# Weighted values in two 512-column matmuls, with a skewed order on all engines and weights laid out by step

## The chip, the cores and the metric

One core of a Trainium2 chip runs the whole program in one launch. The metric is device time in microseconds, the median of three runs. Five engines with their own instruction streams meet at semaphores: TensorE (PE) multiplies, VectorE (DVE), ScalarE (ACT) and GpSimd (POOL) work on tiles, SyncE (SP) issues most DMAs; PEld is TensorE's weight load.

## The reference, cut to what matters

Sixteen sequences of 128 tokens (width 256) pass a gated cross-attention block with a parallel feed-forward, then a mixture of 8 experts with a shared expert.

```python
xn = layer_norm(layernorm(x), ln_g, ln_b);  cn = layer_norm(context, cln_g, cln_b)
q = (xn @ Wq)          # 16 heads of 64
k, v = split(cn @ Wkv) # one head of 64 for all 16 query heads
out = softmax(q k^T / 8) v @ Wo + (silu(gate) * h) @ Wff2     # h, gate = split(xn @ Wff1)
x = x + tanh(g_xattn) * out
f = layernorm(x)
y = sum over top 2 of 8 experts of weight * (silu(f @ up + up_b) @ down + down_b)
x = x + tanh(g_ffn) * (y + silu(f @ sh_up + b) @ sh_down + b)
```

## The kernel before, in words

Every matrix is held as a high and a low part, and a product is three matmuls: high by high, high by low, low by high (`matmul3`, L1610 to L1612). A part that is copied to its high form ("hi") is an ACT copy; the low form ("lo") is a subtraction, on DVE or POOL, of the high form from the full value.

The 2048 tokens go in 8 groups of two sequences (256 tokens); a group has 8 steps, and one step takes four heads of one sequence and one block of the feed-forward. Group 0 (in which the weights are also split into parts) and group 7 are written out apart, groups 1 to 6 are a loop on each engine. What belongs to step s:

- PE scores (6 matmuls of 256 columns), then the hidden block (12), both by `matmul3`
- DVE maximum over each head's row (L1211), ACT four exponentials with their sums (L863), DVE reciprocal (L1261), POOL multiplication of the probabilities by it (L652)
- PE transposes of the four heads' probabilities into `t_ps` (L1788), ACT high part (L826), DVE low part (L1268)
- PE weighted values, `attend`: four matmuls with the high probabilities (L1693) and two with the low (L1696), into one half of the bank `pv_ps`; ACT high part of the attended values (L820), DVE low part (L1163)
- PE output projection, `project`: four matmuls with the high part (L1705), two with the low (L1709)
- for the hidden block: ACT tanh (L843), DVE gating, ACT high part (L834), POOL low part (L661), PE second feed-forward matmul (L1798, L1803)

The order on each engine is written out by hand, step by step, with waits on semaphores. Before, PE's iteration s holds the scores of s, the hidden block of s with the attend of s-2 in its middle, the transposes of s-1, the second feed-forward of s-1 and the projection of s-2. Fill-in work is tied to steps by tables: `PARK_STEPS` (four steps in which a quarter of a routed expert's matrix is split, ACT then POOL L681, to be parked in DRAM), a `send` of token rows to their expert slots in each of the steps 0 to 3 (POOL L644, an indirect DMA), the inverse roots of the layer norms at step 2 (POOL L624), the routing on DVE (the maximum over experts, ranks, slot numbers) in steps 5 to 8 and behind the last step. `MIX_MID` is the order in which three banks rotate among hidden blocks (FF0 to FF7), queries (QP0 to QP3), transposed layer norms (TXx, TXc, X1T), logits (GL), keys (K) and values (V).

Behind group 7 come the residual, the last routing and sends, the shared expert, tables on DVE, and a loop over 39 tiles of expert work (scatter-add into the output, L776). During group 7 SP stores padding rows (L536 to L542), then loads six parked experts (L546), into the memory that the attention weights held.

Of the kernel before, what the change touches and what calls it, by code (L numbers as in the profile page):

```python
# [32 lines left out]
NU = 8  # L33
NFF = FF // P
EPS = 1e-5
LN_STEPS = 9
POW_STEP = 5
WO_T = H * DH // P
# [4 lines left out]
MIX_MID = ["FF0", "QP2", "FF1", "FF2", "QP3", "FF3", "FF4", "X1T", "FF5", "GL", "TXc", "FF6", "FF7",  # L43
           "TXx"] + NEXT
# [36 lines left out]
PARK_STEPS = (2, 4, 5, 7)  # L81
# [34 lines left out]
def program(nc, x, ctx_in, g_xattn, g_ffn, ln_g, ln_b, cln_g, cln_b, Wq, Wkv, Wo, Wff1, Wff2,  # L116
            gate_w, up_w, up_b, down_w, down_b, sh_up_w, sh_up_b, sh_down_w, sh_down_b, out):
    stack = ExitStack()
    with stack:
# [3 lines left out]
        def sem(name):  # L123
# [7 lines left out]
        odd_h = [sb("odd_h_h", [P, KT, P], F32R), sb("odd_h_l", [P, KT, P], F32R)]  # L131
        wf1_t = weights[:, 4096:12288].rearrange("p (a k n) -> p a k n", a=2, k=KT)
        wf1 = [wf1_t[:, 0], wf1_t[:, 1]]
        wf2, wo = [[weights[:, at + 2048 * a:at + 2048 * (a + 1)].rearrange("p (k n) -> p k n", n=D) for a in range(2)]
                   for at in (12288, 16384)]
# [29 lines left out]
        vv = [sb("vv_h", [P, 2, 3 * DH], F32R), sb("vv_l", [P, 2, 3 * DH], F32R)]  # L165
# [14 lines left out]
        minus_half = sb("minus_half", [P, 6])  # L180
        rt = sb("rt", [P, 6])
# [95 lines left out]
        attended = pv_ps[:, 0:GT].rearrange("p (m n) -> p m n", m=2)  # L277
# [48 lines left out]
        pv_filled = sem("pv_filled")  # L326
        oh_done = sem("oh_done")
# [78 lines left out]
        def chunk_split(n):  # L406
# [5 lines left out]
            if c.startswith("ff1"):  # L412
                w = [t.rearrange("p k (h n) -> p (k h) n", h=2)[:, :, 256 * i:256 * i + 256] for t in wf1]
                return src.rearrange("p (k n) -> p k n", k=4), w[0], w[1]
# [57 lines left out]
        def _(sp):  # L472
# [76 lines left out]
            sp.wait_ge(mix_filled, mix_index(f"FF{NU - 1}", NG - 1, False, True) + 1)  # L549
            for e in range(PARK_FROM, 5):  # L550
                load_parked(e)
            sp.wait_ge(ff2_done, NG * NU)
            load_parked(5)
# [7 lines left out]
            load_parked(7)  # L561
# [27 lines left out]
        def _(pool):  # L589
# [42 lines left out]
            def expert_lo(c):  # L632

                src, dst = expert_split(c)
                pool.wait_ge(ring_hi_done, c + 1)
                for m in range(2):
                    for k in range(KT):
                        done = pool.tensor_tensor(dst[:, 2 * m + 1, k], src[:, m, k], dst[:, 2 * m, k].bitcast(F32),
                                                  ALU.subtract)
                done.then_inc(ring_ready, 1)  # L640
# [9 lines left out]

# [355 lines left out]
        def _(dve):  # L1006
# [165 lines left out]
            def iteration(g, first=False, last=False):  # L1172
# [14 lines left out]
                def hidden_values(s):  # L1187
# [6 lines left out]
                    if s == 1:  # L1194
                        small_steps(1)
# [783 lines left out]
```

## Time and profile before

| | before |
|---|---|
| median of 3 runs | 525.68 us (524.4 to 526.67) |
| the profiled execution | 525.86 us |
| its span on the core | 523.8 us |
| mean granted clock | 0.986 |
| PE busy | 494.2 us (94%) in 3998 instructions |
| DVE busy | 387.3 us (74%) |
| ACT busy | 327.5 us (63%) |
| POOL busy | 304.7 us (58%) |

The span runs from the first to the last instruction on the core; the profiled execution's own time has 2.06 us more around it. Busy time counts an instruction from start to end, and matmuls overlap in the array, so PE's share is no measure of its speed; the spacing of its starts is.

### The profile page before, as it was taken

The page shows a single profiled execution, that of the slowest core. Times are in us where ns is not written, and L with a number is a line of the kernel's source. Part 1 is how long each engine was busy: PE and PEld are TensorE (multiplying, and loading weights), DVE is VectorE, ACT ScalarE, POOL GpSimd, SP SyncE. Part 2 cuts the span into 40 slices and gives each one's busy share as a digit, 9 for nine tenths or more (in the row PEclk, how much of TensorE's full clock was granted, in tenths as well). Part 3 has the DMA queues.
Part 4 walks back from the last instruction along what each step waited for, and adds up shares of the span by engine and source line. Part 5 has one row for each costly group of instructions (what it writes and reads, how often), then busy time and mean ns, then how long its engine had stood idle before and what let it go on. Part 6 is the DMA issues. An engine that isn't in the chain of part 4 may idle for free.

```text
span 523.8 us, 13807 instructions
## 1 busy us (share of the span) xinstructions
PE 494.2 (94%) x3998; PEld 480.6 (92%) x3998; DVE 387.3 (74%) x1184; ACT 327.5 (63%) x1093; POOL 304.7 (58%) x349
## 2 busy tenths in 40 slices
PE   6989999999999999999999999999999989999970
PEld 5889999999999999999999999999997879999970
DVE  6667777788777778867887777687667698888860
ACT  2867656756665767576566656675676716767750
POOL 6688637445643855274456437553784444688883
PEclk9989999999999999999999999999999999999995
DMA  7920200021003000300210030004298985778863
GB/s 227 302 88 12 91 13 23 32 83 61 21 20 120 32 31 5 126 25 28 84 58 21 20 120 33 11 16 156 92 345 283 412 307 144 135 135 143 146 74 40
DMA packets 40470, 53.86 MB, mean 103 GB/s; under 512 B 4598, under 2 KB 34219, under 8 KB 39403
## 3 DMA queue, kind: packets, MB, share of 16 engines
q1 hardware_dynamic: 32400, 41.49, 24.1%
q0 software_dynamic: 8000, 11.86, 11.4%
q8 instruction: 18, 0.29, 0.2%
q14 instruction: 26, 0.20, 0.1%
q10 hardware_dynamic: 26, 0.01, 0.0%
HBM read 28.15 MB, written 25.21 MB: 102 GB/s over the span
## 4 chain that ended last, share of the span: by engine, by line
PE 62%; DMA 11%; DVE 11%; issue 6%; POOL 4%; ACT 3%; POOLq 1%; ACTq 0%; DVEq 0%
PE bank L1610 12%; PE bank L1611 11%; PE bank L1612 11%; DMA out_x<-norm_probs,th 9%; PE bank L1693 5%; PE bank L1705 4%; PE bank L1798 4%; PE bank L1788 4%; PE bank L1709 3%; PE bank L1696 3%; PE bank L1803 2%; DVE norm_probs L1048 2%; PE bank L1625 2%; DMA slot_rows<-spare,routing 1%; DVE nmax L1211 1%
## 5 line engine op out<-in xcount | busy, mean ns | idle before, releaser
L652 POOL TENSOR_TENSOR norm_probs<-norm_probs,rden 128x512 f32<-128x512 f32 x64 | 66.7, 1043 | 99.4 <-DVE rden L1261 99.0
L1610 PE MATMUL bank<-acts,weights 128*128 128x256 f32 x384 | 109.5, 285 | 0.0
L1611 PE MATMUL bank<-acts,weights 128*128 128x256 f32 x384 | 108.2, 282 | 0.0
L1612 PE MATMUL bank<-acts,weights 128*128 128x256 f32 x384 | 107.8, 281 | 0.0
L863 ACT ACTIVATE norm_probs<-bank,nmax 128x128 f32<-128x128 f32 x256 | 90.6, 370 | 15.9 <-DVE nmax L1211 15.4
L661 POOL TENSOR_TENSOR acts<-uf,acts 128x256 fp32r<-128x256 f32 x64 | 48.4, 757 | 56.5 <-ACT acts L834 56.4
L776 POOL DMA_INDIRECT out_x<-norm_probs,th x39 | 60.7, 1557 | 22.0 <-DMA out_x<-norm_probs,th 12.3
L1610 PEld LDWEIGHTS bank<-acts,weights 128*128 128x128 f32 x384 | 72.8, 190 | 0.1
L1612 PEld LDWEIGHTS bank<-acts,weights 128*128 128x128 f32 x384 | 72.7, 189 | 0.0
L1611 PEld LDWEIGHTS bank<-acts,weights 128*128 128x128 f32 x384 | 72.5, 189 | 0.0
L834 ACT ACTIVATE acts<-uf 128x256 fp32r<-128x256 f32 x64 | 26.8, 418 | 60.9 <-DVE uf L1201 60.7
L1268 DVE TENSOR_TENSOR acts<-bank,acts 128x512 fp32r<-128x512 f32 x64 | 43.9, 686 | 20.8 <-ACT acts L826 20.7
L863 ACT ACTIVATION_READ_ACCUMULATOR norm_probs<-bank,nmax 128x1 f32 x256 | 53.2, 208 | 0.0
L820 ACT ACTIVATE acts<-bank 128x256 fp32r<-128x256 f32 x64 | 24.5, 382 | 36.3 <-PE bank L1696 36.1
L1798 PE MATMUL bank<-weights,acts 128*128 128x256 f32 x256 | 46.5, 303 | 0.3 <-ACT acts L834 0.3
L1211 DVE TENSOR_REDUCE nmax<-bank 128x4 f32<-128x512 f32 x64 | 43.7, 683 | 2.7 <-PE bank L1612 2.2
L1163 DVE TENSOR_TENSOR acts<-bank,acts 128x256 fp32r<-128x256 f32 x64 | 26.9, 420 | 25.1 <-ACT acts L820 24.8
L644 POOL DMA_INDIRECT slot_rows<-spare,routing x36 | 37.4, 1038 | 12.5 <-issue 6.4
L1705 PE MATMUL bank<-weights,acts 128*128 128x256 f32 x256 | 41.1, 282 | 0.0
L826 ACT ACTIVATE acts<-bank 128x512 fp32r<-128x512 f32 x64 | 38.9, 608 | 2.8 <-PE bank L1788 2.0
L1788 PE MATMUL bank<-ident,norm_probs 128*128 128x128 f32 x256 | 38.5, 273 | 0.1
L1612 PE MATMUL bank<-kz_l,q_t 128*128 128x256 f32 x128 | 36.3, 284 | 0.0
(253 smaller groups left out, 1534.6 us busy)
## 6 DMA issues: line engine op xcount, KB each, us to landing
parked<-stage SPq DMA_DIRECT2D x12, 512.0 KB, 3.5
weights<-parked SPq DMA_DIRECT2D x6, 1024.0 KB, 9.9
slot_rows<-tf SPq DMA_DIRECT2D x8, 680.0 KB, 6.8
spare<-slot_rows SPq DMA_DIRECT2D x39, 136.0 KB, 3.3
xs<-in_x SPq DMA_DIRECT2D x8, 256.0 KB, 3.4
ct<-in_ctx SPq DMA_DIRECT2D x8, 256.0 KB, 2.7
stage<-in_L_ffn_up_w SPq DMA_DIRECT2D x8, 256.0 KB, 2.7
stage<-in_L_ffn_down_w SPq DMA_DIRECT2D x8, 256.0 KB, 3.0
```

The costliest lines, as they stand in the source:

```text
L652: pool.tensor_tensor(pr[:, s % 2], pr[:, s % 2], rden[:, s % 2, :].unsqueeze(2).broadcast_to((P, 4, P)), ALU.mult).then_inc(probs_ready, 1)
L661: pool.tensor_tensor(uT[1][:, s % 2, :], uf[:, :], uT[0][:, s % 2, :].bitcast(F32), ALU.subtract).then_inc(u_ready, 1)
L776: pool.indirect_dma_start(out_rows, bass.IndirectOffsetOnAxis(ap=meta[:, t, 0:1].bitcast(I32), axis=0), ys[:, at:at + D], None, compute_op ...
L863: done = act.activation(pr[:, s % 2, h, :], sc_ps[s % 2][:, h * P:(h + 1) * P], ACT.Exp, bias=nmax[:, s % 2, h:h + 1], accum_out=den[:, s ...
L1211: dve.tensor_reduce(nmax[:, s % 2, :], halves(sc_ps[s % 2], 4), AX.X, ALU.max, negate=True).then_inc(nmax_done, 1)
L1268: dve.tensor_tensor(pT[1][:, :], t_ps[:, :], pT[0][:, :].bitcast(F32), ALU.subtract).then_inc(pT_ready, 1)
L1610: pe.matmul(ps, wts[1], mov[0], start=first, stop=False, skip_group_check=True)
L1611: pe.matmul(ps, wts[0], mov[0], start=False, stop=False, skip_group_check=True)
L1612: return pe.matmul(ps, wts[0], mov[1], start=False, stop=last, skip_group_check=True)
L1705: pe.matmul(at, oT[0][:, m, :], w[:, 2 * (s // 2) + m, :], start=False, stop=False, skip_group_check=True)
L1788: done = pe.transpose(t_ps[:, h * P:(h + 1) * P], pr[:, (s - 1) % 2, h, :], ident[:, :])
L1798: pe.matmul(out_ps[:, b * D:(b + 1) * D], uT[0][:, (s - 1) % 2, b * P:(b + 1) * P], w[:, s - 1, :], start=s == 1 and b == 0 and n == 0, st ...
```

## The change

Six parts.

1. *Weighted values.* The value tiles `vv_h` and `vv_l` become one tile with zeros, high and low part side by side. One 512-column matmul multiplies [high | low] by the high probabilities of all four heads, a second adds [zero | high] by the low ones, into the whole bank `pv_ps`. The upper 64 rows then hold the small terms: ACT copies them (`attended_small`), DVE adds them to the main rows (`attended_sum`), ACT makes the high part from the sum, and POOL, no longer DVE, the low part.
2. *Order.* All engines' iterations are skewed: PE transposes the probabilities of s-1 before the hidden block of s, attends behind it, and projects s-2 between the two attend matmuls.
3. *Fill-in work.* `PARK_STEPS` goes from (2, 4, 5, 7) to (0, 1, 5, 6); the sends go two in step 0, one in step 1 and one in step 3; routing on DVE, the keys, the turned activations and `MIX_MID` move by a step or less.
4. *Layer norms.* Their application moves from DVE (subtract, multiply) to ACT (scale and bias), with one more small DVE step for the bias.
5. *Weights* of the feed-forward are laid out by step, those of the second feed-forward and the projection by row.
6. *Parked experts* are loaded on SP as soon as single steps of the last group are over, in another sequence.

```diff
-MIX_MID = ["FF0", "QP2", "FF1", "FF2", "QP3", "FF3", "FF4", "X1T", "FF5", "GL", "TXc", "FF6", "FF7",
-           "TXx"] + NEXT
+SEND_STEPS = {0: (0, 1), 1: (2,), 3: (3,)}
+MIX_MID = ["FF0", "QP2", "FF1", "FF2", "QP3", "FF3", "X1T", "FF4", "FF5", "GL", "TXc", "FF6", "TXx", "FF7"] + NEXT
-PARK_STEPS = (2, 4, 5, 7)
+PARK_STEPS = (0, 1, 5, 6)
...
-        vv = [sb("vv_h", [P, 2, 3 * DH], F32R), sb("vv_l", [P, 2, 3 * DH], F32R)]
+        vv = sb("vv", [P, 2, 3 * DH], F32R)
+        zero_hi, hi_lo = [[vv[:, b, DH * i:DH * i + P] for b in range(2)] for i in range(2)]
...
+            load_parked(2)
+            sp.wait_ge(ff2_done, NG * NU - 4)
+            load_parked(5)
+            sp.wait_ge(wo_done, NG * NU - 4)
+            load_parked(7)
...
+            def attended_lo(u):
+                pool.wait_ge(oh_done, u + 1)
+                pool.tensor_tensor(oT[1][:, :, :], o_sum[:, :, :], oT[0][:, :, :].bitcast(F32), ALU.subtract
+                                   ).then_inc(o_ready, 1)
...
+            def attended_small(u, very_first):
+                act.wait_ge(pv_filled, u + 1)
...
+                act.activation(o_small, pv_ps[DH:P, :], ACT.Copy).then_inc(small_copied, 1)
...
+            def attended_sum(u, very_first):
+                dve.wait_ge(small_copied, u + 1)
...
+                for a in range(2):
+                    done = dve.tensor_tensor(o_sum[DH * a:DH * a + DH, :, :], o_main[:, :, a, :], o_added[:, :, a, :], ALU.add)
+                done.then_inc(o_summed, 1)
...
-                for n, (w, a) in enumerate(((1, 0), (1, 1), (0, 0), (0, 1))):
-                    pe.matmul(attended, v[w][a], heads[0][:, :, a, :], start=n == 0, stop=False, skip_group_check=True)
+            def attend_high(u, s, very_first):
...
+                pe.matmul(pv_ps[:, :], hi_lo[s % 2], pT[0], start=True, stop=False, skip_group_check=True)
+            def attend_low(u, s):
+                pe.wait_ge(pT_ready, u + 1)
+                pe.matmul(pv_ps[:, :], zero_hi[s % 2], pT[1], start=False, stop=True, skip_group_check=True
+                          ).then_inc(pv_filled, 1)
```

PE's iteration s of the new kernel is, in its order: second feed-forward high of s-2, scores of s, second feed-forward low of s-2, transposes of s-1, hidden block of s, attend high of s-1, project high of s-2, attend low of s-1, project low of s-2 (step 8 has no scores and no hidden block, but the values' transposes).

GpSimd at the start of a middle group, steps 0 to 2, before; L652 is the multiplication of the probabilities, L661 the low part of the hidden block, L644 a send, L624 the inverse roots.

```order
L652 TENSOR_TENSOR norm_probs<-norm_probs,rden 128x512 [waits rden_done]
L661 TENSOR_TENSOR acts<-uf,acts 128x256 [waits uh_done]
L666 REGISTER_ALU [waits row_copied,slots_done]
L644 DMA slot_rows<-spare,routing 18816x272 [waits token_done]
L651 REGISTER_ALU
L652 TENSOR_TENSOR norm_probs<-norm_probs,rden 128x512 [waits rden_done]
L661 TENSOR_TENSOR acts<-uf,acts 128x256 [waits uh_done]
L644 DMA slot_rows<-spare,routing 18816x272
```

The same place now; L696 is the multiplication, L664 the hidden low part, L669 a send, L693 the parking split, L658 the attended low part and L637 the inverse roots.

```order
L696 TENSOR_TENSOR norm_probs<-norm_probs,rden 128x512 [waits rden_done]
L702 REGISTER_ALU [waits row_copied,slots_done]
L669 DMA slot_rows<-spare,routing 18816x272 [waits token_done]
L669 DMA slot_rows<-spare,routing 18816x272
L664 TENSOR_TENSOR acts<-uf,acts 128x256 [waits uh_done]
L692 ISA
L693 TENSOR_TENSOR stage<-stage 128x256 [waits park_hi]
L695 REGISTER_ALU
L696 TENSOR_TENSOR norm_probs<-norm_probs,rden 128x512 [waits rden_done]
L669 DMA slot_rows<-spare,routing 18816x272
L664 TENSOR_TENSOR acts<-uf,acts 128x256 [waits uh_done]
L658 TENSOR_TENSOR acts<-o_sum,acts 128x256 [waits oh_done]
```

Between the first two multiplications stood one send and one low part; now two sends, one low part and one parking split stand there.

PE at the end of a step in the loop, before: the six matmuls of the weighted values, with half a hidden block ahead and half behind.

```order
L1693 MATMUL bank<-acts,vv_l 128x256 [waits pTh_done,o_ready]
L1693 MATMUL bank<-acts,vv_l 128x256
L1693 MATMUL bank<-acts,vv_h 128x256 x2
L1696 MATMUL bank<-acts,vv_h 128x256 [waits pT_ready]
L1696 MATMUL bank<-acts,vv_h 128x256
L1610 MATMUL bank<-acts,weights 128x256
```

The same now, behind a hidden block; L1768 and L1775 are the projection of the step before, L1821 the second feed-forward.

```order
L1755 MATMUL bank<-acts,vv 128x512 [waits pTh_done,o_summed]
L1768 MATMUL bank<-weights,acts 128x256 [waits oh_done]
L1768 MATMUL bank<-weights,acts 128x256 x3
L1760 MATMUL bank<-acts,vv 128x512 [waits pT_ready]
L1775 MATMUL bank<-weights,acts 128x256 [waits o_ready]
L1775 MATMUL bank<-weights,acts 128x256
L1821 MATMUL bank<-weights,acts 128x256 [waits uh_done]
```

Six matmuls of 256 columns have become two of 512, and the projection has moved between them.

ScalarE in one step, before: hidden high part, attended high part, four exponentials, the probabilities' high part, tanh.

```order
L834 ACTIVATE acts<-uf 128x256 [waits ff2_done,mix_freed]
L820 ACTIVATE acts<-bank 128x256 [waits wo_done,pv_filled]
L857 REGISTER_ALU
L863 ACTIVATE norm_probs,den<-bank,nmax 128x128 [waits pT_filled,nmax_done]
L863 ACTIVATE norm_probs,den<-bank,nmax 128x128 x3
L826 ACTIVATE acts<-bank 128x512 [waits pv_filled,pT_filled]
L840 REGISTER_ALU
L843 ACTIVATE th<-bank 128x256 [waits u1_done,mix_filled]
```

One step now: L863 is the probabilities' high part, L857 the attended high part, L922 the exponentials, L851 the copy of the small rows.

```order
L882 ACTIVATE acts<-uf 128x256 [waits ff2_done,mix_freed]
L863 ACTIVATE acts<-bank 128x512 [waits pv_filled,pT_filled]
L857 ACTIVATE acts<-o_sum 128x256 [waits wo_done,o_summed]
L916 REGISTER_ALU
L922 ACTIVATE norm_probs,den<-bank,nmax 128x128 [waits pT_filled,nmax_done]
L922 ACTIVATE norm_probs,den<-bank,nmax 128x128 x3
L888 REGISTER_ALU
L891 ACTIVATE th<-bank 128x256 [waits u1_done,mix_filled]
L851 ACTIVATE odd_t<-bank 64x512 [waits o_summed,pv_filled]
```

The probabilities' high part of the step before has moved from behind the exponentials to ahead of them.

## Rows read from the trace of the kernel before

**Rows 1.** The page, chain by engine (part 4) and DMA issues (part 6).

```profile
PE 62%; DMA 11%; DVE 11%; issue 6%; POOL 4%; ACT 3%; POOLq 1%; ACTq 0%; DVEq 0%
...
weights<-parked SPq DMA_DIRECT2D x6, 1024.0 KB, 9.9
```

**Rows 2.** Windows: length, busy PE, PEld, DVE, ACT, POOL, clock, DMA, GB/s.

```profile
356.96:401.94 44.98, 43.79 (x356) 42.20 (x355) 31.70 (x96) 28.96 (x105) 29.41 (x51) 1.00 0.62 199
204.30:252.20 47.90, 47.57 (x399) 47.11 (x399) 36.77 (x115) 31.01 (x115) 25.36 (x28) 1.00 0.14 50
```

**Rows 3.** Timeline of PE: start, duration, what; first and last of two stretches.

```profile
210.12 0.28 PE L1610 MATMUL bank<-acts,weights 128*128 128x256 f32 x1
...
212.49 0.28 PE L1612 MATMUL bank<-acts,weights 128*128 128x256 f32 x1
...
403.24 0.40 PE L1610 MATMUL bank<-xmT_t,weights 128*128 128x512 f32 x1
...
405.34 0.40 PE L1610 MATMUL bank<-xmT_t,weights 128*128 128x512 f32 x1
```

**Rows 4.** The chain that ended last: start, time on the chain, what.

```profile
219.21 0.44 PE bank L1788 x4
...
431.50 0.38 PE bank L1610
```

**Rows 5.** Timeline of one step in a middle group, four engines.

```profile
238.56 0.38 ACT L820 ACTIVATE acts<-bank 128x256 fp32r<-128x256 f32 x1 [0.67 <-PE bank L1696]
...
238.84 0.36 ACT L863 ACTIVATE norm_probs<-bank,nmax 128x128 f32<-128x128 f32 x1
...
239.77 0.60 PE L1788 MATMUL bank<-ident,norm_probs 128*128 128x128 f32 x4
...
240.37 0.18 DVE L1261 RECIPROCAL rden<-den 128x4 f32<-128x4 f32 x1 [0.33 <-ACT norm_probs L863]
240.41 0.60 ACT L826 ACTIVATE acts<-bank 128x512 fp32r<-128x512 f32 x1
...
240.63 1.04 POOL L652 TENSOR_TENSOR norm_probs<-norm_probs,rden 128x512 f32<-128x512 f32 x1 [1.22 <-DVE rden L1261]
...
240.90 0.38 ACT L843 ACTIVATE th<-bank 128x256 f32<-128x256 f32 x1
```

**Rows 6.** Groups by line and shape: busy us and mean ns, then idle before.

```profile
L1211 DVE TENSOR_REDUCE nmax<-bank 128x4 f32<-128x512 f32 x64 | 43.7, 683 | 2.7 <-PE bank L1612 2.2
...
L1163 DVE TENSOR_TENSOR acts<-bank,acts 128x256 fp32r<-128x256 f32 x64 | 26.9, 420 | 25.1 <-ACT acts L820 24.8
...
L624 POOL TENSOR_TENSOR ry<-var,minus_half 128x6 f32<-128x6 f32 x6 | 8.2, 1360 | 0.0
```

**Rows 7.** Timeline of GpSimd: a send and what follows.

```profile
219.88 1.00 POOL L644 DMA_INDIRECT slot_rows<-spare,routing  x1 [0.16 <-issue]
220.91 1.05 POOL L652 TENSOR_TENSOR norm_probs<-norm_probs,rden 128x512 f32<-128x512 f32 x1
```

**Rows 8.** Timeline of DVE and POOL around a two-column subtraction.

```profile
389.78 2.81 POOL L638 TENSOR_TENSOR weights<-stage,weights 128x256 fp32r<-128x256 f32 x4
...
390.20 2.42 DVE L1331 TENSOR_TENSOR routing<-routing 128x2 f32<-128x2 f32 x1
```

**Rows 9.** Timeline of GpSimd in group 0: the first and last multiplication.

```profile
23.86 1.04 POOL L652 TENSOR_TENSOR norm_probs<-norm_probs,rden 128x512 f32<-128x512 f32 x1 [0.46 <-DVE rden L1261]
...
60.98 1.04 POOL L652 TENSOR_TENSOR norm_probs<-norm_probs,rden 128x512 f32<-128x512 f32 x1 [0.65 <-DVE rden L1261]
```

**Rows 10.** Timeline of PE and DVE: end of group 7, and the residual.

```profile
401.55 0.40 PE L1696 MATMUL bank<-acts,vv_h 128*128 128x256 f32 x2
...
404.22 0.74 DVE L1404 SCALAR_TENSOR_TENSOR xs<-bank,gates,xs 128x512 f32<-128x512 f32 x1
```

**Rows 11.** Timeline of SP's issues in group 7.

```profile
376.16 12.64 SPq L536 DMA_DIRECT2D slot_rows<-tf  x8
...
398.89 2.65 SPq L546 DMA_DIRECT2D weights<-parked  x5
```

More of the change, by code:

```diff
@@ L1649, in values @@
                     done = pe.transpose(b[:, i * P:(i + 1) * P], kvT[:, i * P:(i + 1) * P], ident[:, :])
+                if g is not None and not first:
+                    done = count_choices(b[:, GT:], g - 1)
                 done.then_inc(mix_filled, 1)
@@ new lines, in ff2_low, with probs_T @@
+                def ff2_low(s):
+                    u = g * NU + s
+                    pe.wait_ge(u_ready, u + 1)
+                    for b in range(2):
+                        done = pe.matmul(out_ps[:, b * D:(b + 1) * D], uT[1][:, s % 2, b * P:(b + 1) * P],
+                                         wf2[0][:, s, :], start=False, stop=False, skip_group_check=True)
+                    done.then_inc(ff2_done, 1)
+                def probs_T(s):
+                    u = g * NU + s
+                    pe.wait_ge(probs_ready, u + 1)
+                    if not (first and s == 0):
+                        pe.wait_ge(pT_ready, u)
+                    for h in range(4):
+                        done = pe.transpose(t_ps[:, h * P:(h + 1) * P], pr[:, s % 2, h, :], ident[:, :])
+                    done.then_inc(pT_filled, 1)
@@ L1762, in iteration @@
                         scores(s)
[L1763 to L1766 removed]
+                    if s == 0:
+                        queries(2, g, first, last, g)
+                    if s == 2:
+                        queries(3, g, first, last, g)
                     if s == 5 and not first:
@@ L1806, in iteration @@
-                    if 2 <= s <= NU:
-                        chunk([5, 9][(s - 2) // 4])
-                        project(u - 2, s - 2, False)
-                    if s == NU - 1 and not last:
-                        norm_T("TXx", g, first, last, g + 1)
-                attend(g * NU + (NU - 1), NU - 1, False)
+                    if s == NU and not last:
+                        values(g, first, last, g + 1)
+                    if s >= 1:
+                        attend_high(u - 1, s - 1, first and s == 1)
@@ L1812, in iteration @@
+                    if s == NU - 1 and not last:
+                        keys(g, first, last, g + 1)
+                    if s >= 2:
+                        project_low(u - 2, s - 2, False)
+                if not last:
+                    queries(0, g, first, last, g + 1)
+                    queries(1, g, first, last, g + 1)
+                ff2_high(NU - 1)
+                ff2_low(NU - 1)
                 if last:
                     return
-                values(g, first, last, g + 1)
```

465 lines of the change are left out of this document (241 added, 224 removed).

## The prediction, made before the changed kernel was run

> **What bounds the kernel now.** I read the shares of the chain that ended last first [rows 1]: TensorE carries 62% of it, DMA and VectorE 11% each. The windows then split the span [rows 2]: one middle group lasts 47.9 us (399 matmuls, PE busy 47.57 of it), while VectorE, ScalarE and GpSimd are busy 36.77, 31.01 and 25.36 us. A busy PE says little by itself, so I read the spacing of its starts [rows 3]: twenty 256-column steps take 2.37 us, 0.1185 each; nine 512-column steps 2.10 us, 0.233 each. Four transposes take 0.44 [rows 4]. A group has 348 matmuls of 256 columns, 46 transposes and 5 small ones: 41.2 + 5.0 + 0.55 = 46.8 us. Of the remaining 1.1 us, 0.33 shows as idle PE, the rest is fragments. So inside the groups TensorE's rate is the bound and there is almost no stall to win.
>
> **The matmuls removed.** Each step issues six 256-column matmuls for weighted values and afterwards two of 512: 6 x 0.1185 - 2 x 0.233 = 0.245 us, 1.96 per group, 15.7 in all. The trace prices the new shape directly, on another operand [rows 3].
> The Trainium skill, "TensorE: Matmul & The Clock Gate", section "Back-to-back issue gap", gives about 131 ns for 512 columns in a stream of load-and-multiply pairs. By it the two would cost 0.26 us and the saving would be 0.45 per step, 28.7 in all; the trace's 233 ns disagrees, and the row decides.
>
> **What the skew puts in a loop.** In the new order TensorE transposes the probabilities of step s-1 ahead of the hidden layer of step s, and ScalarE copies them and the attended values of s-2 ahead of the exponentials of s. That closes one loop per step, which the rows of one step price [rows 5]: transposes 0.60 + 0.04 to the copy (239.77 to 240.41), copy 0.49 to the next start (240.90), attended copy 0.28 (238.56 to 238.84), exponentials 1.53 (238.84 to 240.37), reciprocal 0.26 (to 240.63), multiplication 1.04, about 0.05 back: 4.29 us. An ordinary step's matmuls are 30 x 0.1185 + 0.47 + 0.44 = 4.47. It fits, by 0.18. Three places in a group don't fit.
>
> *Steps 0 and 1.* scores(0) to a finished multiplication: six matmuls 0.71, the last one's 0.28 less its spacing 0.16, maximum 0.68 [rows 6], exponentials 1.53, 0.26, 1.04, and twice 0.05 between engines: 4.48. TensorE reaches the transposes after 36 matmuls, 4.27: 0.25 us idle, rounded up. GpSimd then has, ahead of the next multiplication, two sends (1.00 and the 0.16 ahead of it, with 0.03 behind: 1.19 each [rows 7]), the hidden low part and a parking part (0.70 each, a fourth of the 2.81 in [rows 8]) and its own 1.04: 4.8 us. TensorE between the two transposes has 0.44 + 24 x 0.1185 + 0.47 = 3.75. Idle: 1.05. Together **+1.3**; before, one send stood there and the transposes came behind the hidden block, so nothing waited.
>
> *Step 2.* One send, two low parts, the inverse roots 1.36 [rows 6], a parking part and the multiplication: 5.7 us, against 5.88 of matmuls (this step has 12 of queries more). The roots also wait for the variance, which VectorE now computes behind the low part of the probabilities; bounds 0 and 0.65 (VectorE's low part at 0.68 late), **+0.15** taken, near the low end, as GpSimd has the send and both low parts to do in that time.
>
> *Step 8.* After the last exponentials ScalarE has three 512-wide and three 256-wide copies (tanh, the turned x, the small half, the keys', the hidden high part), 3 x 0.49 + 3 x 0.28 = 2.3 us, before it may copy the last probabilities; these are there after 0.26 + 1.04 + 0.05 + 0.64 = 2.0. So the copy is 0.3 late, and attend_high comes 0.3 + 0.64 + 0.65 = 1.6 after the transposes start, with about 1.0 of matmuls in between: 0.6. Behind it the last low parts cost some 0.25 more. **+0.85**, bounds 0.6 and 1.3.
>
> The 0.33 of idle PE goes, as it stands at VectorE's normalizations, which move to ScalarE. New copies and sums: attended_small is priced by the 512-column copy at 0.49, attended_sum by twice 0.42 [rows 6], the low part on GpSimd by 0.70. They lie beside the matmuls, since projection follows a step later. Without that cover, projection would wait for the chain of the four, 0.49 + 0.84 + 0.28 + 0.70 = 2.3 us per step. Sum of a middle group: -1.96 - 0.33 + 1.3 + 0.15 + 0.85 = **0.0**, bounds -0.4 and +1.1; six of them: **0**.
>
> **Group 0** is GpSimd's: from its first to its last multiplication it runs 23.86 to 62.02 [rows 9]. It now does, without a gap, 8 multiplications (8.3), 6 weight splits at 2.8 (16.8), 13 low parts at 0.70 (9.1), and the roots and one 512-wide subtraction (2.2 together, by 1.04 and below 1.36): 36.4 us, ending at 60.3. **-1.7.**
>
> **Group 7 and the drain.** From 356.96 to its last attend at 401.55 [rows 10] the kernel takes 44.6 us, 1.2 of it idle PE [rows 2]. Afterwards 44.6 - 1.96 - 1.66 (14 matmuls that now stand behind the last attend) - 1.2 + new stalls of 2.1 (0.25 + 0.35 at steps 0 and 1, without parking; 0.85 at step 8; 0.65 taken for weight parts ahead of a multiplication) = 41.9, so -2.7. But the path from there to the residual becomes matmul 0.39, copy 0.6, sum 0.84 and then 2.2 of routing on VectorE, 4.0 against 2.67 (401.55 to 404.22): +1.3. **-1.4.**
>
> **Parked experts.** SP issues the pad stores from 376.16 and first reaches a parked load at 398.89 [rows 11]; by then most steps of group 7 are over, so the earlier wait points move nothing. The five are issued by 401.54 and land in 9.9 us [rows 1]; the tile loop starts at 431.50 [rows 4]. **0**, covered by 20 us; without the cover it would be one load's 10 us. The pads' issue hides the edit. The weight layout changes only addresses: 0.
>
> Sum: 0 - 1.7 - 1.4 = -3.1 on the profiled execution's 525.86 (span 523.8 and 2.06 around it; median of the runs 525.68): **522.7 us**.
>
> **Rivals.**
> *A: the skew covers more.* If steps 2 and 8 do not stall, because ScalarE's small copies fall into gaps that my starts do not show, each group falls by 1.0: 7.0 more, 515.7. For it: ScalarE is idle 16.9 of 47.9 us [rows 2]. Against it: the stall of steps 0 and 1 is made of instruction times alone. With no stall at all (another 1.3 per group) it would be 507.
>
> *B: the step loop is the bound, and it ends slower.* GpSimd takes 64 more SBUF instructions of 0.70 us. VectorE's subtraction on two columns at 390.20 took 2.42 us while GpSimd ran 2.81 from 389.78 [rows 8]: a VectorE instruction that reads only SBUF stood until GpSimd was done. In steps 6 and 7 five such routing instructions stand ahead of the next maximum. If they lose 0.8 us there, and the loop of 4.29 comes 0.2 beyond TensorE's 4.47 in one more step, a group gains 1.0: 7.0 over seven groups, 529.7. It decides from a loss of 0.18 per step.
> The Trainium skill, "SBUF — State Buffer", section "SBUF: two separate sides", says that VectorE and GpSimd share one pair of ports as an exclusive lock for a whole instruction. By that rule, the trace agrees: the 2.42 us end where GpSimd's 2.81 end.
>
> *C: 512 columns cost far less than here.* At a spacing near the 256-column one, 0.13, a step would save 0.2 us more, 13 in all: about 510. Nothing in the rows speaks for it.
>
> **How the numbers follow.** The forecast's case 0.50, A 0.25, B 0.23, C 0.02. Half a per cent (2.6 us) is about what a measurement of this kernel can tell from no change. The forecast's own range, from the bounds of a middle group (-0.4 and +1.1), is 519 to 530; a little under half of it is faster by over 0.5%. Faster: 0.25 + 0.02 + 0.22 = 0.49; same 0.27; slower 0.23 + 0.01 = 0.24. Eight in ten lie between 512 and 531: the low end reaches from A toward no stall at all, the high end past B.
>
> **What would show it.** In the profile after: attend as two 512-column lines of 64 at a spacing of 0.233; middle groups of 47.5 to 48.5 us at a granted clock of 1.00; TensorE idle before the transposes' line behind GpSimd's multiplication, largest in step 1 and about 1 us; GpSimd busy near 31 us per group, ScalarE near 37; parked loads issued at the end of the pads, not in step 3. Wrong it would be if groups come out below 47 us, if the second transposes do not wait for GpSimd, or if the time from the residual to the end is not the 119.6 us of before (404.22 to 523.8).

## The result and the profile after

| | before | after |
|---|---|---|
| median (4 runs each, same chip) | 526.17 us (524.4 to 527.88) | 548.82 us (547.89 to 549.73) |
| ratio, 95% interval | | 1.0431, 1.0405 to 1.0457 |
| span of the profiled execution | 523.8 us | 546.9 us |

The change is slower by 4.3%, outside the range. In all ratios here one execution is left out, e8's at 560.87 us, which ran in a slower state at a lower granted clock (0.953) than the others of that kernel. Taking the first scores of each group as marks, the 23.1 us of span lie so: up to group 1 2.3 us (69.59 to 71.90), the six middle groups 17.6 us (287.37 to 304.93), group 7 up to the residual 2.0 us (47.26 to 49.31), the tail 1.2 us.

The chain by engine in the profile after, which answers to [rows 1]:

```profile
issue 24%; PE 20%; POOL 17%; ACT 15%; DVE 10%; DMA 10%; POOLq 2%; ACTq 1%; DVEq 0%
```

TensorE fell from 62% to 20%; the chain now runs through all engines. Windows of the profile after, columns as in [rows 2]: group 0, a middle group, and a stretch inside group 0.

```profile
19.99:71.90 51.91, 45.92 (x343) 42.77 (x342) 38.87 (x91) 40.78 (x126) 42.89 (x58) 0.97 0.26 82
...
224.55:275.35 50.80, 47.35 (x369) 44.40 (x368) 41.55 (x118) 39.02 (x129) 30.80 (x36) 1.00 0.14 47
...
42.00:44.70 2.70, 2.70 (x14) 2.70 (x14) 2.62 (x6) 1.76 (x3) 2.70 (x4) 0.50 0.00 0
```

A middle group takes 50.80 us instead of 47.9, with four matmuls fewer in each of its eight steps. VectorE is busy 41.55 us instead of 36.77. In group 0 the granted clock is 0.50 for a while, the lower of its two levels (1.2 of 2.4 GHz). That is not new: the kernel before has such a stretch in its group 0 too.

```profile
28.30:31.30 3.00, 2.91 (x14) 2.91 (x15) 1.82 (x9) 0.53 (x2) 3.00 (x5) 0.51 0.01 3
```

TensorE in that middle group, from its timeline: every matmul with over 0.2 us of idle time ahead of it, with the idle time and its releaser in brackets, and two attend matmuls in a row (231.15 and 231.39).

```profile
229.25 0.66 PE L1840 MATMUL bank<-ident,norm_probs 128*128 128x128 f32 x4 [0.29 <-POOL norm_probs L696]
...
231.15 0.40 PE L1755 MATMUL bank<-acts,vv 128*128 128x512 f32 x1
231.39 0.43 PE L1760 MATMUL bank<-acts,vv 128*128 128x512 f32 x1
...
234.14 0.66 PE L1840 MATMUL bank<-ident,norm_probs 128*128 128x128 f32 x4 [0.90 <-POOL norm_probs L696]
...
242.70 0.47 PE L1755 MATMUL bank<-acts,vv 128*128 128x512 f32 x1 [0.50 <-ACT acts L863]
...
263.87 0.47 PE L1755 MATMUL bank<-acts,vv 128*128 128x512 f32 x1 [0.64 <-ACT acts L863]
...
265.18 0.50 PE L1760 MATMUL bank<-acts,vv 128*128 128x512 f32 x1 [0.33 <-DVE acts L1295]
...
268.73 0.28 PE L1745 MATMUL bank<-gate_t 128*128 128x24 f32 x1 [0.29 <-DVE gate_t L1414]
...
269.61 0.47 PE L1755 MATMUL bank<-acts,vv 128*128 128x512 f32 x1 [0.38 <-ACT acts L863]
```

The spacing of the new matmul is 0.24, as priced. The first two waits are those of steps 0 and 1. Of the others four are behind the probabilities, whose high part ScalarE copies and whose low part VectorE then subtracts, and one behind the routing's gates. The idle time is counted from the end of the matmul ahead, 0.28 us after its start, while in a run of matmuls the next one starts after 0.1185; so a stall costs about 0.16 more than its idle time. Measured as spacing beyond the usual one, the waits are 0.45, 1.05, 0.66, 0.80, 0.53, 0.47 and 0.51, with 0.27 ahead of the transposes of step 7: 4.7 us per group.

What ScalarE waited for ahead of 242.70: timeline of GpSimd, VectorE and ScalarE in steps 2 and 3.

```profile
237.01 1.36 POOL L637 TENSOR_TENSOR ry<-var,minus_half 128x6 f32<-128x6 f32 x1 [0.30 <-DVE var L1097]
238.36 0.72 POOL L693 TENSOR_TENSOR stage<-stage 128x256 fp32r<-128x256 f32 x1
238.40 0.70 DVE L1099 TENSOR_TENSOR rt<-ry 128x6 f32<-128x6 f32 x1
239.05 1.03 POOL L696 TENSOR_TENSOR norm_probs<-norm_probs,rden 128x512 f32<-128x512 f32 x1
239.14 0.97 DVE L1101 SCALAR_TENSOR_TENSOR rt<-rt,var 128x6 f32<-128x6 f32 x1
240.34 0.17 DVE L1105 SCALAR_TENSOR_TENSOR shift<-moments,ry 128x6 f32<-128x6 f32 x1
240.54 0.20 ACT L903 ACTIVATE gates_in<-gates 128x1 f32<-128x1 f32 x1 [0.73 <-DVE shift L1105]
240.68 1.10 ACT L869 ACTIVATE norm_probs<-xs,shift,ry 128x256 f32 x2
```

Two VectorE instructions on six columns take 0.70 and 0.97 us, each ending just as a GpSimd instruction that began ahead of it ends; the bias (L1105), with GpSimd idle, takes 0.17. ScalarE stands at the normalization until they are done, with the copies that TensorE needs queued behind it. Now two routing instructions, with two other groups of VectorE's, by line in a middle group: first before (columns as in [rows 6])

```profile
L1048 DVE TENSOR_SCALAR norm_probs<-xs,moments,ry 128x256 f32 x4 | 2.8, 734 | 0.0
...
L1035 DVE TENSOR_SCALAR var<-moments 128x2 f32<-128x2 f32 x3 | 0.9, 352 | 0.0
...
L1349 DVE TENSOR_TENSOR gate_t<-routing 128x16 fp32r<-128x16 f32 x1 | 0.2, 165 | 0.0
L1331 DVE TENSOR_TENSOR routing<-routing 128x2 f32<-128x2 f32 x1 | 0.2, 163 | 0.0
```

and after:

```profile
L1396 DVE TENSOR_TENSOR routing<-routing 128x2 f32<-128x2 f32 x1 | 1.2, 1206 | 0.0
L1414 DVE TENSOR_TENSOR gate_t<-routing 128x16 fp32r<-128x16 f32 x1 | 1.2, 1204 | 0.0
```

Before, these two took 0.16 in the middle groups, but VectorE was held there too: two of the four normalizations (L1048) took 0.75 and 1.37 us beside GpSimd's low parts (249.76 and 250.43) where the other two took 0.41, and one variance (L1035) took 0.74 instead of 0.16. In the new order the normalizations are ScalarE's, and each of the two routing instructions stands beside one of GpSimd's turned low parts. ScalarE's exponential of the routing then waits for the held subtraction, and the copy of the probabilities that TensorE needs (L863) stands behind it:

```profile
262.60 0.20 ACT L975 ACTIVATE routing<-routing 128x2 f32<-128x2 f32 x1 [1.41 <-DVE routing L1396]
262.71 0.40 ACT L882 ACTIVATE acts<-uf 128x256 fp32r<-128x256 f32 x1
263.13 0.60 ACT L863 ACTIVATE acts<-bank 128x512 fp32r<-128x512 f32 x1
```

So the mechanism is that of rival B. By the Trainium skill ("SBUF — State Buffer", "SBUF: two separate sides") the shared ports are held for a whole instruction; these rows, each held by one GpSimd instruction, agree.

### The profile page after: what moved, and what is told of

The parts are those of the page before. It is cut to its first block, busy times and chain, and to the rows that moved or that the text cites. A ratio compares the mean times of both kernels' runs of the same rounds, so it can differ in the third digit from the quotient of the medians.

```text
span 546.9 us, 13638 instructions
## 1 busy us (share of the span) xinstructions
PE 491.3 (90%) x3742; PEld 459.1 (84%) x3742; DVE 421.6 (77%) x1215; ACT 387.4 (71%) x1206; POOL 348.9 (64%) x413
## 4 chain that ended last, share of the span: by engine, by line
issue 24%; PE 20%; POOL 17%; ACT 15%; DVE 10%; DMA 10%; POOLq 2%; ACTq 1%; DVEq 0%
DMA out_x<-norm_probs,th 8%; ACT norm_probs L922 5%; POOL slot_rows L669 3%; PE bank L1675 3%; PE bank L1677 3%; PE bank L1676 3%; POOL norm_probs L696 2%; POOL acts L658 2%; POOL acts L664 2%; PE bank L1768 2%; POOL ry L637 2%; PE bank L1840 2%; DVE rt L1099 2%; ACT acts L863 2%; POOL weights L630 2%
## 5 line engine op out<-in xcount | busy, mean ns | idle before, releaser
L922 ACT ACTIVATE norm_probs<-bank,nmax 128x128 f32<-128x128 f32 x256 | 90.1, 368 | 22.5 <-DVE nmax L1277 22.5
L696 POOL TENSOR_TENSOR norm_probs<-norm_probs,rden 128x512 f32<-128x512 f32 x64 | 66.5, 1039 | 59.3 <-DVE rden L1312 59.2
L664 POOL TENSOR_TENSOR acts<-uf,acts 128x256 fp32r<-128x256 f32 x64 | 47.2, 738 | 40.4 <-ACT acts L882 39.9
L658 POOL TENSOR_TENSOR acts<-o_sum,acts 128x256 fp32r<-128x256 f32 x64 | 47.1, 736 | 29.9 <-ACT acts L857 29.3
L1229 DVE TENSOR_TENSOR o_sum<-bank,odd_t 64x256 f32<-64x256 f32 x128 | 52.7, 412 | 5.7 <-ACT odd_t L851 4.7
L922 ACT ACTIVATION_READ_ACCUMULATOR norm_probs<-bank,nmax 128x1 f32 x256 | 53.2, 208 | 0.0
L851 ACT ACTIVATE odd_t<-bank 64x512 fp32r<-64x512 f32 x64 | 38.1, 596 | 19.6 <-PE bank L1760 18.3
L863 ACT ACTIVATE acts<-bank 128x512 fp32r<-128x512 f32 x64 | 38.0, 594 | 19.6 <-PE bank L1840 19.1
L1840 PE MATMUL bank<-ident,norm_probs 128*128 128x128 f32 x256 | 40.5, 281 | 10.6 <-POOL norm_probs L696 9.8
L669 POOL DMA_INDIRECT slot_rows<-spare,routing x36 | 37.7, 1048 | 14.0 <-issue 7.6
L1768 PE MATMUL bank<-weights,acts 128*128 128x256 f32 x256 | 42.6, 288 | 0.3 <-ACT acts L857 0.3
L1840 PEld LDWEIGHTS bank<-ident,norm_probs 128*128 128x128 f32 x256 | 28.5, 142 | 16.1 <-POOL norm_probs L696 15.5
L1821 PE MATMUL bank<-weights,acts 128*128 128x256 f32 x256 | 41.3, 283 | 0.0
```

The costliest lines, as they stand in the source:

```text
L658: pool.tensor_tensor(oT[1][:, :, :], o_sum[:, :, :], oT[0][:, :, :].bitcast(F32), ALU.subtract).then_inc(o_ready, 1)
L664: pool.tensor_tensor(uT[1][:, s % 2, :], uf[:, :], uT[0][:, s % 2, :].bitcast(F32), ALU.subtract).then_inc(u_ready, 1)
L669: pool.indirect_dma_start(slot_rows[:, :], bass.IndirectOffsetOnAxis(ap=slot[:, k:k + 1], axis=0), rows[:, k // 2, :], None).then_inc(rout ...
L696: pool.tensor_tensor(pr[:, s % 2], pr[:, s % 2], rden[:, s % 2, :].unsqueeze(2).broadcast_to((P, 4, P)), ALU.mult).then_inc(probs_ready, 1)
L922: done = act.activation(pr[:, s % 2, h, :], sc_ps[s % 2][:, h * P:(h + 1) * P], ACT.Exp, bias=nmax[:, s % 2, h:h + 1], accum_out=den[:, s ...
L1229: done = dve.tensor_tensor(o_sum[DH * a:DH * a + DH, :, :], o_main[:, :, a, :], o_added[:, :, a, :], ALU.add)
```

## The experiments

All times are medians against the kernel before on the same chip (526.1 to 527.1 us). "Group" is one middle group at granted clock 1.00: 47.9 before, 50.80 after. Two rows are exceptions: e8 has no such group (four of its six took 52.1 us at 0.97; the row is one of the two at 0.94, shown below), and e9's row is one of two, while its other four took 51.6 at 0.97.

| run | median us | ratio, 95% interval | group us |
|---|---|---|---|
| e1 norm behind probs | 552.83 | 1.0471 (1.0417 to 1.0526) | 51.10 |
| e2 exp behind tanh | 547.08 | 1.0413 (1.0363 to 1.0463) | 50.72 |
| e3 both | 551.53 | 1.0478 (1.0449 to 1.0508) | 51.0 |
| m1 two matmuls only | 517.29 | 0.9818 (0.9792 to 0.9845) | 46.76 |
| e4 GpSimd light start | 543.27 | 1.0326 (1.0288 to 1.0364) | 50.06 |
| e5 routing behind sum | 545.06 | 1.0361 (1.0313 to 1.0410) | 50.12 |
| e6 three edits | 541.44 | 1.0262 (1.0210 to 1.0313) | 49.32 |
| e7 norms on VectorE | 552.58 | 1.0501 (1.0453 to 1.0549) | 51.30 |
| e8 sum ahead of bias | 554.52 | 1.0501 (1.0456 to 1.0545) | 53.64 |
| e9 routing later | 552.93 | 1.0486 (1.0441 to 1.0531) | 50.48 |
| s1 parked as before | 548.49 | 1.0388 (1.0348 to 1.0429) | 50.83 |
| f1 GpSimd waits | 538.27 | 1.0212 (1.0147 to 1.0277) | 49.02 |
| f2 all edits | 531.22 | 1.0092 (1.0059 to 1.0125) | 48.10 |
| n1 attended low, one column | 543.62 | 1.0324 (1.0271 to 1.0378) | 50.70 |
| b1 extra GpSimd, before | 536.38 | 1.0182 (1.0129 to 1.0235) | 49.33 |
| f3 group ends | 532.02 | 1.0092 (1.0058 to 1.0127) | 47.82 |

**First theory: two waits at the head of ScalarE's stream.** e1 and e2 move one instruction each down its stream, e3 both:

```diff
 if s >= 1: hidden_high(s - 1); probs_hi(u - 1)
 if s >= 2: attended_hi(u - 2)
+if s == 3: act.wait_ge(ln_step, ...); normalized(x_tiles(g - 1), ...)   # e1: was ahead of hidden_high
 ... exponentials, tanh
+if s == 7: second_exp(g - 1)                                            # e2: was ahead of hidden_high
```

> One part undone: in step 3 ScalarE's normalization of the residual rows, with its wait for VectorE's bias, stands behind the two copies (hidden high part, probabilities' high part) and not ahead of them. Theory (a wait at the head of ScalarE's stream): the idle TensorE ahead of the high attend of step 2 (0.66 us in each of six middle groups, 2.48 in group 0, 1.10 in group 7, 7.5 in all) goes, and the kernel comes to 541 to 543 us. Rival (the engines together carry too much per step, and the wait only shows where it surfaces): the same time is lost at the next place, and it stays above 546.

> The other wait: in step 7 ScalarE's exponential of the routing stands behind the tanh of the step, and not ahead of the hidden high part and the probabilities' high part. Theory: the idle TensorE ahead of the two attend matmuls of step 6 (0.80 + 0.53 us per middle group) and of the transposes of step 7 (0.27) goes: 1.4 to 1.6 per group, 9 in all, 539 to 541 us. Rival (load per step): above 546.

> Both edits. Theory: they add up, 16 us, 532 to 534; what is left over the kernel before is the stall of steps 0 and 1 and of step 8. Rival (load per step): the two overlap and it stays above 540.

The theory fell. e2's group is as long as after (50.72), e1's and e3's are 0.3 and 0.2 us longer. In e1 the wait ahead of 242.70 is gone, but the exponentials of step 3 now come late and TensorE waits 0.33 at the next transposes, at one place after another. The wait was released by a chain further up, and moving one waiter only moves where it surfaces.

**The matmuls by themselves.** m1 puts two 512-column matmuls into the kernel before, without the sum they need:

```diff
-four 256-column matmuls with pT[0], two with pT[1], into attended
+pe.matmul(pv_ps[:, :], v[1][0], pT[0][:, :], start=True, ...)
+pe.matmul(pv_ps[:, :], v[0][0], pT[1][:, :], start=False, stop=True, ...)
```

> The kernel before with two 512-column matmuls in place of the six, and nothing else of the change; the sum of the upper and lower rows is left out, so the attended values are not the reference's and the copies that the sum needs are missing. Theory (spacing of the rows: 0.245 us saved per step, in the seven groups that TensorE bounds): 13 to 15 us less than before, 511 to 513. Rival 1 (512 columns cost as two of 256 plus a gap, nothing saved): within 3 us of before. Rival 2 (0.131 us per 512 columns): 24 to 28 us less, below 503.

It saves 9 us; its group, by the window

```profile
210.50:257.26 46.76, 45.95 (x369) 44.36 (x368) 37.41 (x114) 31.11 (x115) 25.29 (x28) 1.00 0.15 51
```

is 1.2 us shorter, not 1.96. The starts of the scores show 0.23 to 0.26 in each of steps 3 to 6, as priced, 0.11 in step 2, and only 0.12 of the 0.73 that the three attends from step 7 on should give: there TensorE now waits 0.66 us ahead of a low projection for VectorE's attended low part (0.37 before) and 0.15 for the low probabilities.

```profile
248.34 0.50 PE L1706 MATMUL bank<-weights,acts 128*128 128x256 f32 x2 [0.66 <-DVE acts L1163]
```

So the price was right, and about 0.8 us of the gain per group turned into waits of another engine's chain.

**Second theory: serial stretches.** e4 lightens GpSimd at the group's start, e5 moves VectorE's routing behind the sum, e6 does both (and e2's edit, and two key copies later), e7 puts the normalizations back on VectorE.

```diff
-SEND_STEPS = {0: (0, 1), 1: (2,), 3: (3,)}
+SEND_STEPS = {0: (0,), 1: (1,), 2: (2,), 3: (3,)}     # e4; parking splits on GpSimd in steps 3, 4, 6, 7
 # e5, VectorE:
+attended_sum(u - 1)
 best_experts(g - 1); ...                              # was ahead of attended_sum
```

> GpSimd's queue at a group's start is lightened: one send in each of steps 0 to 3 (instead of two, one, none, one), and the parking splits go to GpSimd's steps 3, 4, 6 and 7 instead of 1, 2, 6 and 7; ScalarE's halves stay. Theory now (serial stretches: GpSimd's queue from the first send to the inverse roots releases VectorE's bias, which releases ScalarE, which releases TensorE, so that each edit further down only shifts the loss): the idle TensorE ahead of the transposes of steps 0 and 1 (0.45 + 1.05 us) and ahead of the high attend of step 2 (0.66) goes, 2.1 us per middle group and some more in group 7, 12 to 14 in all, 535 to 537 us. Rival (every step is full on ScalarE and VectorE, so the loss moves on): above 544.

> VectorE's routing instructions of steps 6 and 7 (the two-column subtraction that takes 1.21 us beside GpSimd's turned low part, and the 16-column sum that takes 1.20) stand behind the attended sum of the step instead of ahead of it, and ScalarE's routing exponential behind the tanh. Theory: the blocked instruction no longer holds up the sum and the next maximum; of the 1.9 us of idle TensorE in steps 7 and 8 some 1.0 goes, 7 in all, 540 to 543 us. Rival (full steps): above 546.

> Both of these edits, and ScalarE's two key copies of step 7 behind the last probabilities' and attended copies of step 8. Theory: the parts add, 3.2 us or more per middle group, 525 to 530 us, near the kernel before. Rival (full steps): above 538.

> One part of the change undone: the three normalizations of a group are on VectorE again (subtract and multiply), behind the hidden values of steps 2, 4 and 6, so ScalarE loses 3.3 us per group and its wait for the bias, and VectorE gains 2.2. Theory (serial stretches; from step 5 to 8 the chain runs through ScalarE and VectorE): ScalarE's stretch shortens by 1.1 and VectorE's lengthens by 0.73 in the same place, 0 to 1 us less per group, 541 to 549. Rival (VectorE is the fuller of the two, so the move to ScalarE was worth its price): slower, above 551.

e4 gave back 0.74 us per group: the 1.05 of step 1 fell to 0.23, but the wait ahead of the high attend stayed (0.82 instead of 0.66), since the roots then wait 0.81 us for VectorE's variance (0.30 after, in the row at 237.01). e5 gave 0.68, as the subtraction fell from 1.21 to 0.35. e6 adds them up (49.32), but by its median it falls short, and two of its groups take 1.5 us more, with a stretch at half clock behind a wait of 1.12 that all six have. e7 is slower: VectorE is busy 43.71 us there; ScalarE was the better place for the normalizations.

**Third theory: the blocked instruction.** e8 lifts both holders of step 2's wait at once, as the second theory asks; e9 adds the routing of steps 7 and 8.

```diff
 if s == 2:                                            # e8, VectorE
+    attended_sum(u - 1)                               # was behind small_steps(5)
     small_steps(5)                                    # e8 has e1's order on ScalarE too
```

> The kernel of the three edits, and step 2 and 3 reordered: VectorE's attended sum stands ahead of the steps that follow GpSimd's inverse roots, and ScalarE's normalization of the residual rows behind the hidden, probabilities' and attended copies. Either edit alone would leave the other wait in front. Theory (the stretch GpSimd, VectorE's bias, ScalarE holds TensorE at the high attend of step 2): its 0.80 us of idle TensorE goes in six middle groups, with 0.9 to 2 us in groups 0 and 7: 534 to 537 us. Rival (full steps, the loss moves on as it did when ScalarE's block alone was moved): above 540.

> That kernel, and in steps 7 and 8 the routing later: VectorE's subtraction and index search stand ahead of the reciprocal of step 7 and no longer behind the sum of step 6, ScalarE's routing exponential behind the small copy, and TensorE's three counting matmuls behind the last projection of step 8 and not ahead of the last attend. Theory: of the idle TensorE in steps 7 and 8 (0.75 ahead of the low attend of step 6, 0.29, and 1.12 ahead of the counting) 1.3 to 1.8 us go per group, and the stretches at half clock behind the 1.12 with them: 523 to 528 us, at or below the kernel before. Rival (full steps): above 533.

Both came out slower than the changed kernel. VectorE, GpSimd and TensorE in one group of e8, from the timeline of the execution that took 560.87 us:

```profile
246.58 0.75 POOL L665 TENSOR_TENSOR acts<-uf,acts 128x256 fp32r<-128x256 f32 x1
246.65 2.08 DVE L1113 SCALAR_TENSOR_TENSOR shift<-moments,ry 128x6 f32<-128x6 f32 x1
247.27 0.75 POOL L659 TENSOR_TENSOR acts<-o_sum,acts 128x256 fp32r<-128x256 f32 x1
247.97 0.73 POOL L694 TENSOR_TENSOR stage<-stage 128x256 fp32r<-128x256 f32 x1
...
249.98 0.50 PE L1769 MATMUL bank<-acts,vv 128*128 128x512 f32 x1 [1.79 <-DVE acts L1303]
```

and the windows of that group and of the 4 us behind the wait:

```profile
230.79:284.43 53.64, 49.93 (x369) 47.48 (x368) 41.60 (x119) 39.05 (x129) 30.72 (x36) 0.94 0.13 45
250.00:252.00 2.00, 2.00 (x10) 1.96 (x11) 1.02 (x3) 1.98 (x10) 0.33 (x1) 0.61 0.00 0
252.00:254.00 2.00, 2.00 (x12) 2.00 (x12) 1.43 (x5) 1.27 (x4) 1.83 (x3) 0.53 0.01 4
```

The bias on six columns stood 2.08 us, through three GpSimd instructions in a row, with the maximum and the low part of the probabilities behind it. TensorE waited 1.79 us, and the 4 us behind ran at granted clocks of 0.61 and 0.53. The hold does not hang on that execution: all six middle groups of e9, profiled at 552.81 us, show the same 2.08. f1 adds one wait to this kernel, on GpSimd:

```diff
+if s == 3:
+    pool.wait_ge(ln_step, ln_base(g + 1) + LN_STEPS)  # until VectorE's bias is written
 hidden_lo(s - 1, u - 1)
```

> The kernel with the sum ahead of the bias, and one wait more: at the start of step 3 GpSimd waits until VectorE's bias is written, before it begins the hidden low part. Theory (a VectorE instruction with both operands in SBUF stands until GpSimd's run of instructions ends: the bias took 2.08 us there beside three GpSimd instructions, 0.17 alone): the bias comes 1.5 to 1.8 us earlier, the 1.95 us of idle TensorE ahead of the low attend of step 2 shrinks to 0.3 or less, and the stretch at half clock behind it goes: 535 to 541 us. Rival (GpSimd is simply too full): a wait can only delay GpSimd, so 552 or more.

The wait takes 16 us off the time (554.52 to 538.27; 15.4 by e8's three shorter executions). The bias and the next GpSimd addition in f1's timeline:

```profile
234.42 0.17 DVE L1115 SCALAR_TENSOR_TENSOR shift<-moments,ry 128x6 f32<-128x6 f32 x1
...
234.84 0.76 POOL L665 TENSOR_TENSOR acts<-uf,acts 128x256 fp32r<-128x256 f32 x1
```

The bias takes 0.17 again, and no idle TensorE is left at the low attend (0.34 is, at the next transposes). A wait that can only delay GpSimd made the kernel faster, so what had been lost was VectorE's time beside GpSimd's run, and not GpSimd's capacity. Most of this loss was e8's own, though: against e6, from which e8 starts, f1 is 3 us faster (541.44 to 538.27; 49.32 to 49.02 per group). The wait alone in the changed kernel was not tried, so how much of its loss is held VectorE and how much the order of the waits is not separated. b1 tries the other direction, in the kernel before (the second subtraction waits for the first):

```diff
+for i in range(2):
+    pool.tensor_tensor(idle_sum, ident[:, 0:120], ident[:, 0:120], ALU.subtract)   # behind hidden_lo
```

> The kernel before with two more GpSimd subtractions per step (120 columns each, on data that nothing else uses, behind the hidden low part); GpSimd is busy 25 of 48 us per group there, so by load alone they fit. Theory (the blocking): VectorE's small instructions and the next multiplication are held up now and then, 528 to 533 us. Rival (only the chain through GpSimd's own results counts): 526 to 527.5, as before.

It costs 10 us, more than expected, with GpSimd busy only 31 of 49.3 us. Of VectorE and TensorE in one group of it:

```profile
238.46 0.76 DVE L1047 SCALAR_TENSOR_TENSOR ry<-rt,ry 128x6 f32<-128x6 f32 x1
239.26 1.17 DVE L1054 TENSOR_SCALAR norm_probs<-xs,moments,ry 128x256 f32 x2
...
240.58 0.63 PE L1631 MATMUL bank<-ident,norm_probs 128*128 128x128 f32 x4 [0.42 <-DVE norm_probs L1054]
...
265.14 0.36 PE L1616 MATMUL bank<-acts,weights 128*128 128x256 f32 x1 [0.50 <-POOL acts L631]
```

The first wait is the blocking, the second GpSimd's own queue ahead of the turned rows. So both count there; b1 alone does not separate them.

**The rest.** n1 takes GpSimd's new low part away (one column of 256 is left), s1 undoes the order of the parked loads.

```diff
-pool.tensor_tensor(oT[1][:, :, :], o_sum[:, :, :], ...)       # n1
+pool.tensor_tensor(oT[1][:, :, 0:1], o_sum[:, :, 0:1], ...)
-sp.wait_ge(mix_filled, mix_index("FF3", ...)); load_parked(2); ...          # s1
+sp.wait_ge(mix_filled, mix_index(f"FF{NU - 1}", ...)); load_parked(2); load_parked(3); load_parked(4); ...
```

> The changed kernel with GpSimd's new attended low part cut to one column of 256; the low part of the attended values is left out but for that column. The prediction had these 64 instructions beside the matmuls, at no cost: by it 547 to 550 us. Theory (GpSimd's runs hold up VectorE's small instructions and the roots): 0.65 us less in each run, so the bias of step 3 comes 0.7 us or more earlier and the routing is blocked less: 538 to 544 us.

> The changed kernel with the parked experts loaded as before the change: three behind the last hidden block, two behind the last second feed-forward, one behind the last projection. The prediction's term for this part, 0: the pads' issue and the 20 us up to the tile loop hide it, 547 to 551 us as the changed kernel. Rival (the loads now land late, or in the way of the last sends): 552 or more.

n1 lands in the theory's range, but not for the theory's reason: its middle group is 50.70, as after. What it gives back is in group 0 (49.17 instead of 51.91) and behind group 6 (168.6 instead of 170.1), where weight splits fill GpSimd; of the 2.7 in group 0 about half may be spread between runs, as e2, whose edit is not in group 0, took 50.51 there. In the middle groups the roots waited for VectorE's variance (0.30 in the row at 237.01), so GpSimd was not late there. s1 is level with the changed kernel: the order of the parked loads costs and gives nothing that these runs can tell.

f2 and f3 put the findings together: f2 is e9 with f1's wait and the parking splits out of step 7, f3 three edits more at the group ends.

```diff
-PARK_STEPS = (0, 1, 5, 6)                             # f2
+PARK_STEPS = (0, 1, 2, 4)
+POOL_PARK = (3, 4, 5, 6)
+if s == (3 if first else 2): small_steps(5)           # f3; counting and choice sums later too
```

> The kernel with the later routing, this wait of GpSimd, and the parking splits moved out of step 7 (ScalarE steps 0, 1, 2, 4; GpSimd steps 3, 4, 5, 6). Theory: 1.95 us and the half-clock stretch go as above, and of the 1.9 us left in steps 7 and 8 some 0.7: 526 to 533 us. Rival (GpSimd too full): 546 or more.

> The kernel of all edits, and three more: in step 8 VectorE's choice sums stand behind the last low part of the probabilities and not ahead of it; in group 7 the counting matmuls stand behind the last projection; in group 0, where no residual rows are to be normalized, VectorE's steps behind the inverse roots come one step later, behind the low part of the probabilities. Theory: 0.4 us per middle group (the wait for the low attend of step 7), 0.8 in group 7, and in group 0 the 1.96 us of idle TensorE and some 2 us at half clock behind it: 6 us less, 524 to 527 us, level with the kernel before. Rival (what is left is full engines): 529 or more.

f2 recovers 17.6 of the 22.6 us, with the same matmuls and copies as the changed kernel; so most of the loss was order, not work. f3's middle group is 47.82, 0.3 shorter, as expected; but its group 0 is 52.49, because there the later steps hold up the attended sum instead, and the median did not move. Neither beats the kernel before. In the middle groups the matmuls' 1.96 us are still paid back by waits at the group's start and end; in groups 0 and 7 GpSimd's weight splits stand ahead of the attended low parts. A version in the old order with the sum added was not tried.

## Why the prediction was wrong

- **The matmuls removed:** right in price (0.24 spacing against 0.233); wrong in that all of it counted. In the old order m1 gives 1.2 of 1.96 us per group.
- **Steps 0 and 1:** predicted 0.25 and 1.05, measured 0.45 and 1.05. **Step 2:** no idle time at the transposes, 0.15 forecast. **Step 8:** 0.85 forecast; 0.27 + 0.47 + 0.51 = 1.25.
- **"Three places in a group don't fit"** is the step that failed. Two more did not: 0.66 ahead of the high attend of step 2, 0.80 + 0.53 ahead of those of step 6. I had booked the move of the normalizations to ScalarE as a gain of 0.33 and set nothing against it, and had not asked what ScalarE's instructions wait for. The normalization waits for a bias, the last of four VectorE instructions behind GpSimd's roots; the routing exponential, moved from the end of step 6 to the head of step 7, waits for a subtraction. Both stood ahead of the copies that TensorE needs. Middle groups were forecast at +0.0 and came at +2.9: stalls of 4.7 us as listed, and some shorter ones, against 1.96 of matmuls. That most of this was order and not load is shown by f2; that moving one waiter does not lift them, by e1 to e3.
- **Rival B** named the mechanism and the sign (0.23), and its 529.7 was too low by 19 us. The GpSimd line of [rows 8] is four splits of 0.70 us, and the 2.42 us reach over all four: it agrees with ports that are held, but not, as I wrote, with a hold of one whole instruction. Rival B counted a loss of 0.8 in the routing of steps 6 and 7; the routing alone lost 2.1 (two instructions at 1.2 instead of 0.16), the roots' steps 1.2 more, and the order carried it to TensorE in both halves of the group.
- **Group 0:** forecast -1.7, measured +2.3 up to group 1. The work was counted right (GpSimd busy 36.27 us, 36.4 forecast), but GpSimd does not run "without a gap": from its first to its last multiplication it takes 40.6 us (23.43 to 64.06). The longest wait of TensorE there, 2.32 us behind the bias with 2.70 us at clock 0.50 after it, is not what is new: before, 2.30 us stood in the same group behind GpSimd's hidden low part, with 3.00 us at 0.51. New are 1.52 and 0.50 ahead of the first two transposes, 0.38 and 0.29 behind GpSimd's attended low part, and 0.78 ahead of an attend at the end.
- **Group 7:** forecast -1.4, measured +2.0. Up to the last attend it takes 43.8 us instead of 41.9, and from there to the residual 5.6 instead of 4.0, with routing instructions held again beside GpSimd (0.73 at 423.05). **Tail:** expected unchanged, 1.2 longer; no run shows why.
- **The range:** the terms of a middle group bound it at -0.4 and +0.96, not +1.1; the miss is far beyond either.
- **Parked experts:** 0, as s1 shows.

## What to carry to other kernels

When work moves to GpSimd or its order changes, list VectorE's small instructions that read only SBUF and fall beside GpSimd's runs, and what waits for them; here they cost up to a run of three or four GpSimd instructions (2.08 and 2.42 us) and not their own 0.17 us. An instruction that is moved brings its wait along: price what stands behind it on its engine if the wait is long. Where a short critical VectorE chain meets a busy GpSimd, holding GpSimd back until the chain is done can be a cheap repair, as in f1.

## What the runs showed of the hardware

A VectorE instruction that reads only SBUF can be held through several GpSimd instructions in a row: four in [rows 8] (2.42 us) and three in all middle groups of e8 and e9 (2.08 us). By the Trainium skill ("SBUF — State Buffer", "SBUF: two separate sides") the one that starts first has the ports for a whole instruction; these holds go beyond it, and the rows decide. Not every hold does: after, at 238.40, the held instruction ended with the first of two GpSimd instructions that follow each other, and only the next was held by the second. What decides between the two is open.

Beside GpSimd's sends such instructions mostly ran free (in e8 L1107 and L1109 at 0.18 and 0.17 beside the send that began at 245.51), but the last one, L1111 at 245.94, took 0.68, up to that send's end. Instructions that read PSUM were not held: the attended sums (L1229) kept their 0.41 us each throughout.

Stretches at half clock came with TensorE waits of 1.8 to 2.3 us in group 0 of both kernels, in e8's middle groups and in four of e9's, but not always: in e4 and e5 the same 2.32 us of group 0 passed at clock 1.00, and in e9 two of six middle groups with waits of 1.78 and 1.79 did. Of the six waits of 1.12 in e6, two were followed by one. So a long stall can cost more than its own length, but these runs do not tell when.
